# A dense matrix for the first 512 nodes, built in parts, with the wide one-hots on VectorE

## The diff under test

The dense matrix covers 4 tiles (512 nodes) instead of 2. That moves the first edge step that gathers: 35 groups (245 chunks) in each layer are gathered instead of 41 (287), and 24 groups (168 chunks) are built densely instead of 17 (119). A group of the dense build is summed in four parts of 2, 2, 2 and 1 chunks, each with a window of destinations of its own, at most 20 wide (up to 40 for a whole group before). So a wide one-hot has at most 500 columns (1000 before) and one matmul; over the whole build they have 45,250 columns instead of 69,650. Each part is added into the matrix by itself: 96 additions instead of 17, with 24,850 columns in all instead of 9,950. The wide one-hots move from ScalarE (Abs, then Relu) to VectorE (one instruction), the one-hots of the source from VectorE (one instruction) to ScalarE (Abs, then Relu). The build takes 22 edge steps (27 before), and its product with the table is made tile by tile while the build goes on. The blocks of nodes, the loads of the expert weights and their splitting into high and low parts are rescheduled; the split of Wo moves to the start of layer 2. Cut to its core:

```diff
-DT = 2
+DT = 4
 DN = DT * T
...
+PARTS = [(0, 2), (2, 2), (4, 2), (6, 1)]
+NPART = len(PARTS)
+def width(first, n):
+    p = first / E
+    p += 4 * sqrt(p * (1 - p) / E)
+    q = p - n / E * (1 + 4 / sqrt(n))
+    return min(512 // NT, ceil(N * (p * p - max(q, 0.0) ** 2)) + 2)
...
-NS = 8
-DENSE_STEPS = 27
-APPLY_FROM, APPLY_STEPS = 28, 5
-B1 = [(21, 4), (17, 4), (13, 4), (9, 4), (6, 3), (0, 2), (4, 2), (3, 1), (2, 1)]
+NS = 12
+LEAD = 4
+B1 = [(21, 4), (17, 4), (13, 4), (0, 2), (9, 4), (2, 2), (7, 2), (5, 2), (4, 1)]
+K1 = [5, 10, 16, 20, 24, 28, 30, 33, OG]
+DENSE_STEPS = 22
+APPLY = {0: range(12, 15), 1: range(16, 19), 2: range(20, 23), 3: range(23, 26)}
+EARLY_BLOCKS, EARLY_FROM, EARLY_STEPS = 5, 28, 7
-LOW_AT = [1, 1, 6, 7, 28, 29, 30, 31, 34, 35, 36, 37]
+LOW_AT = [3, 4, 5, 6] + [CLOSED + n for n in range(2, 6)]
...
@@ ScalarE
-        def wide_onehots(i):
-                oh = one_hot_d[q % ND][:, 0:w]
-                a.activation(oh, iota_d[:, 0:w], ACT.Abs, bias=nkey[:, q:q + 1]).then_inc(s_dense_abs, 1)
-                act.wait_ge(s_dense_abs, q + 1)
-                a.activation(oh, oh, ACT.Relu, bias=ewd[:, q:q + 1], scale=newd[:, q:q + 1]).then_inc(s_dense_d, 1)
+        def source_onehots(i, c):
+                oh = one_hot_s[q % NS]
+                a.activation(oh, iota[:, :], ACT.Abs, bias=nsrc[:, g, cc:cc + 1]).then_inc(s_dense_abs, 1)
+                act.wait_ge(s_dense_abs, q + 1)
+                a.activation(oh, oh, ACT.Relu, bias=ones2[:, 0:1], scale=-1.0).then_inc(s_dense_s, 1)
...
+        for piece in range(len(LOW_AT), PIECES):
+            split_piece(piece)
         root(NB1 + 2)
...
@@ TensorE
         def dense(n):
-            if c == 0 and g >= 2:
-                pe.wait_ge(s_dense_take, g - 1)
+            if c == first and p >= 2:
+                pe.wait_ge(s_dense_take, p - 1)
             pe.wait_ge(s_dense_d, n + 1)
             pe.wait_ge(s_dense_s, n + 1)
-            w = NT * SLAB[g]
-            ps = (psH_f, psY_f)[g % 2]
-            for first in range(0, w, 512):
-                end = min(w, first + 512)
-                last = q.matmul(ps[:, first:end], one_hot_s[n % NS], one_hot_d[n % ND][:, first:end],
-                                start=c == 0, stop=c == C - 1)
-            last.then_inc(s_dense_used, 1)
+            w = NT * part_width(g, k)
+            q.matmul(psY[:, p % 2, 0:w], one_hot_s[n % NS], one_hot_d[n % ND][:, 0:w], start=c == first,
+                     stop=c == first + count - 1).then_inc(s_dense_used, 1)
...
@@ VectorE
-        def dense_onehots(i):
-                v.tensor_scalar(one_hot_s[n % NS], iota[:, :], smod[:, n:n + 1], None, ALU.is_equal).then_inc(s_dense_s, 1)
+        def wide_onehots(i, c):
+                v.tensor_scalar(one_hot_d[n % ND][:, 0:w], iota_d[:, 0:w], key[:, g, cc:cc + 1], ewd[:, g, cc:cc + 1],
+                                ALU.is_equal, ALU.mult).then_inc(s_dense_d, 1)
...
-        def dense_take(g):
-            dve.wait_ge(s_dense_used, (g + 1) * C)
-            part = dense_A[:, :, ds(start, w)]
-            v.tensor_tensor(part, part, (psH_f, psY_f)[g % 2][:, 0:NT * w].rearrange("p (j d) -> p j d", d=w),
-                            ALU.add).then_inc(s_dense_take, 1)
+        def dense_takes(i, c):
+                if n % C == sum(PARTS[k]) - 1:
+                    dve.wait_ge(s_dense_used, n + 1)
+                    part = dense_A[:, :, ds(bases[k][1], w)]
+                    v.tensor_tensor(part, part, psY[:, p % 2, 0:NT * w].rearrange("p (j d) -> p j d", d=w),
+                                    ALU.add).then_inc(s_dense_take, 1)
...
         for i in range(OG):
-            onehots(0, (i + 1) * C, (i + 2) * C)
-            dense_onehots(i + 1)
-            for g in range(DG):
-                if (g + 1) * C - 1 in dense_chunks(i - 1):
-                    dense_take(g)
+            for c in range(C):
+                onehots(0, (i + 1) * C + c, (i + 1) * C + c + 1)
+                wide_onehots(*next_to(i, c, LEAD))
+                if i + c > 0:
+                    dense_takes(*next_to(i, c, -1))
```

More of the change, by code:

```diff
@@ L100 @@
 TERMS = 64 + NE
-K1 = [DENSE_CLOSED if b == (0, DT) else min(OG, groups_needed(b[0])) for b in B1]
-K2 = [0 if b == (0, DT) else min(OG, groups_needed(b[0])) for b in B2]
+DENSE_BLOCKS = [b for b in B1 if sum(b) <= DT]
+K2 = [0 if sum(b) <= DT else min(OG, groups_needed(max(b[0], DT))) for b in B2]
 assert K1 == sorted(K1) and K2 == sorted(K2)
[L105 to L108, removed]
+assert all(k >= (groups_needed(b[0]) if b[0] >= DT else max(APPLY[sum(b) - 1]) + 2) or k == OG for b, k in zip(B1, K1))
+assert all((TILE_GROUPS[t] * C - 1) * DENSE_STEPS // (DG * C) < APPLY[t][0] for t in range(DT))
+assert max(LOW_AT) < OG
+assert FIRST >= TILE_GROUPS[DT - 2]
+EARLY_TILES = [t for b in B1[:EARLY_BLOCKS] for t in range(b[0], sum(b))]
+EARLY_TILES += [t for t in range(DT - 1) if t not in EARLY_TILES]
+LATE_TILES = [t for b in B1[:-1] for t in range(b[0], sum(b)) if t not in EARLY_TILES]
+LAST_TILES = [t for t in range(B1[-1][0], sum(B1[-1]))]
 AT_CONV, AT_VARIANCE, AT_RSTD, AT_GAIN, AT_X1, AT_X1_RSTD, AT_HNT = range(1, NE)
@@ L129, in reach @@
         return second[e]
-    steps, step = 4 * NE - 2, NE * (k - 1) + e - 1
+    steps, step = 4 * NE - 6, NE * (k - 1) + e - 1
     return min(OCH, second[1] + (OCH - second[1]) * step // steps)
@@ L136, with dense_chunks, part_of, part_width @@
 FILL = 5
-def dense_chunks(i):
-    return range(min(i * DCH // DENSE_STEPS, DCH), min((i + 1) * DCH // DENSE_STEPS, DCH))
+def dense_chunks(i, c):
+    at = [min((i * C + n) * DCH // (C * DENSE_STEPS), DCH) for n in (c, c + 1)]
+    return range(*at)
+def part_of(c):
+    return min(c // 2, NPART - 1)
+def part_width(g, k):
+    return WIDTH[k == NPART - 1][g]
+def next_to(i, c, by):
+    return divmod(i * C + c + by, C)
 def limits():
@@ L154, in limits, with lower_limits @@
     return lim
+def lower_limits():
+    return [float(T * sum(g >= n for n in TILE_GROUPS)) for g in range(G)]
 def runs(values):
@@ L272, in build_inside @@
     low = pre_sb("low", [128, G])
-    dense = pre_sb("dense", [128, 1, DG])
+    parts = pre_sb("parts", [128, 2, DG, NPART])
+    widths = pre_sb("widths", [128, 2, DG, NPART])
     flag = pre_sb("flag", [128, 4])
@@ L278, in build_inside @@
     degf = pre_sb("degf", [128, NT])
+    par_st = pre_sb("par_st", [5 * NE * HALF, 2, 128])
+    par_T = pre_sb("par_T", [128, 2, 5, NE * HALF])
+    dcol = pre_sb("dcol", [128, CH], I32)
+    acol = pre_sb("acol", [128, CH], BF16)
+    bcol = pre_sb("bcol", [128, CH], BF16)
+    wrest = pre_sb("wrest", [128, CH])
+    oh_a = pre_sb("oh_a", [128, CH, 8], BF16)
+    oh_b = pre_sb("oh_b", [128, CH, 16], BF16)
+    ohw = pre_sb("ohw", [128, CH, 8, 3], BF16)
+    ew3 = pre_sb("ew3", [128, CH, 3], BF16)
+    iota_i = pre_sb("iota_i", [128, T], I32)
+    iota_b = pre_sb("iota_b", [128, 16], BF16)
+    iota_pi = pre_sb("iota_pi", [128, 1], I32)
+    iota_p = pre_sb("iota_p", [128, 1])
     xstat = pre_sb("xstat", [128, BT, 6])
@@ L345, in build_inside @@
     s_early = sem("s_early")
-    s_wst_in = [sem(f"s_wst_in{n}") for n in range(2)]
+    s_raw_in = [[sem(f"s_raw_in{t}_{n}") for n in range(NE // 2)] for t in range(3)]
     s_w_hi, s_w_lo = sem("s_w_hi"), sem("s_w_lo")
@@ L380, in build_inside @@
     NB1, NB2 = len(B1), len(B2)
+    SPREAD = [k + 1 < DENSE_STEPS for k in K1]
     norm_before = [sum(n for _, n in (B1 + B2)[:i]) for i in range(NB1 + NB2 + 1)]
@@ L410, in in_groups @@
         return t[:, :].rearrange("p (g c) -> p g c", c=C)
+    A_CLEARS = 5 + ceil((NT * DN - NT * D) / (NT * D // 5))
+    POOL_SET = 12 + sum(len(list(runs(v))) for v in (limits(), lower_limits(), *WIDTH))
     block = ctx.enter_context(nc.Block())
@@ L458, in _, with load_weights @@
         sp.dma_start(gW_sb[:, :, :], gW[1].rearrange("(k p) n -> p k n", p=128)).then_inc(s_gw_in, 16)
[L460 to L465, removed]
+        def load_weights(t):
+            for e in range(NE):
+                sp.dma_start(raw[t][:, e, :, :], (W1, W2, Wo)[t][e].rearrange("(k p) n -> p k n", p=128)
+                             ).then_inc(s_raw_in[t][e // 2], 16)
         def load_normed(b):
@@ L494, in _ @@
         for i in range(OG):
-            for piece in range(2, PIECES):
-                if i == LOW_AT[piece - 2]:
-                    stage_piece(piece)
+            if i == DENSE_STEPS + 1:
+                sp.wait_ge(s_dense_used, DCH)
+                sp.wait_ge(s_dense_take, DG * NPART)
+                load_weights(1)
+            if i == CLOSED + 1:
+                sp.wait_ge(s_apply, len(DENSE_BLOCKS))
+                load_weights(2)
             for b in range(NB1):
@@ L576, in _ @@
             p.tensor_scalar(xb, xb, -FINITE_MAX, FINITE_MAX, ALU.max, ALU.min).then_inc(s_x_clean, 1)
[L577 to L584, removed]
+        for first, end, value in runs(lower_limits()):
+            p.memset(low[:, first:end], value).then_inc(s_pool, 1)
```

(152 more changed lines are left out.)

245 lines of the change are left out of this document (118 added, 127 removed).

## What the kernel has to compute

```python
ew = clip(abs(edge_weight), 1e-6);  deg = segment_sum(ew, dst) + 1;  dis = rsqrt(deg)
h = layernorm(x)
for W, b, g, be in two layers:
    xw  = h @ W
    agg = segment_sum((dis[src] * ew * dis[dst])[:, None] * xw[src], dst) + (dis * dis)[:, None] * xw
    h   = relu(layernorm(agg + b, g, be)) + h
x = x + h
f = layernorm(x)                        # experts: three matmuls each, in fp32
w = softmax(f @ Wr + br)
out = x + sum_e w[:, e] * (relu(bn(relu(bn(f @ W1[e])) @ W2[e])) @ Wo[e] + bo[e])
```

## The kernel as it stood

| | before |
| --- | --- |
| median of 3 runs | 1132.07 us |
| the profiled execution | 1133.44 us, its span 1131.3 us |
| TensorE matmuls busy | 985.9 us (87%) |
| VectorE busy | 779.0 us (69%) |
| ScalarE busy | 612.1 us (54%) |
| GpSimd busy | 610.6 us (54%) |
| indirect gathers | 574, 1007 ns each on GpSimd |
| edge matmuls (L958) | 1148 instructions, 302.4 us |
| mean granted TensorE clock | 0.946 |

### Profiler output for the unedited kernel

The page is one execution under the profiler, slowest core; times in us unless marked ns, Lnnn a source line. Parts: engine busy times, 40 slices in busy tenths (PEclk is TensorE's granted clock), DMA queues, the critical chain, the costliest instruction groups (busy, mean ns, idle before and its releaser), DMA issues.

```text
span 1131.3 us, 15890 instructions
## 1 busy us (share of the span) xinstructions
PE 985.9 (87%) x5203; PEld 805.9 (71%) x5203; DVE 779.0 (69%) x2032; ACT 612.1 (54%) x947; POOL 610.6 (54%) x651
## 2 busy tenths in 40 slices
PE   2942778999999898839789999999999999999898
PEld 1841546576656675628678888888888888887797
DVE  6885675857465757465676886878678687866654
ACT  3735566879997112013545545465554545566564
POOL 7304777777775777646725766567466656200000
PEclk9965899999999987978899999999999999999999
DMA  6209545444434545342313324223322422110000
GB/s 180 95 7 319 165 123 179 140 121 140 122 106 122 176 136 177 111 133 85 103 47 103 99 79 146 61 82 91 114 85 83 141 66 82 41 47 1 19 1 14
DMA packets 69455, 117.16 MB, mean 104 GB/s; under 512 B 11455, under 2 KB 50838, under 8 KB 69374
## 3 DMA queue, kind: packets, MB, share of 16 engines
q0 software_dynamic: 27552, 75.27, 23.0%
q1 hardware_dynamic: 41822, 40.87, 11.4%
HBM read 99.79 MB, written 16.31 MB: 103 GB/s over the span
## 4 chain that ended last, share of the span: by engine, by line
PE 55%; DVE 20%; ACT 7%; POOL 6%; issue 6%; DMA 5%; DVEq 0%; SPq 0%; ACTq 0%; POOLq 0%
PE psH L1073 18%; PE psE L958 13%; PE psY L1073 8%; POOL ring L619 6%; DMA ring<-table,srcs 4%; PE psH L980 4%; PE psY L980 4%; DVE onehot L1438 3%; ACT hid L800 3%; PE psY L985 2%; DVE hid_lo L1655 2%; DVE acc L1719 2%; PE psN L1024 2%; ACT hid_hi L803 1%; DVE stats L1501 1%
## 5 line engine op out<-in xcount | busy, mean ns | idle before, releaser
L619 POOL DMA_INDIRECT ring<-table,srcs x574 | 578.3, 1007 | 328.7 <-issue 171.8
L958 PE MATMUL psE<-ring,onehot 128*128 128x256 f32 x1148 | 302.4, 396 | 65.9 <-DMA ring<-table,srcs 57.8
L958 PEld LDWEIGHTS psE<-ring,onehot 128*128 128x128 f32 x1148 | 214.7, 196 | 134.7 <-issue 91.5
L800 ACT ACTIVATE hid<-psH,hid_b,hid_s 128x512 f32<-128x512 f32 (+2 forms) x224 | 162.8, 727 | 190.1 <-PE psH L1073 169.9
L1655 DVE TENSOR_TENSOR hid_lo<-hid,hid_hi 128x512 fp32r<-128x512 f32 (+2 forms) x224 | 140.1, 633 | 148.9 <-ACT hid_hi L803 148.6
L1438 DVE TENSOR_SCALAR onehot<-iota,dm,ew 128x128 f32<-128x128 f32 x574 | 158.9, 359 | 0.3 <-DVE agg L1406 0.3
L803 ACT ACTIVATE hid_hi<-hid 128x512 fp32r<-128x512 f32 (+2 forms) x224 | 131.3, 586 | 7.3
L1073 PE MATMUL psY<-w_hi,hid_hi 128*128 128x256 f32 x400 | 120.5, 301 | 13.5 <-DVE hid_lo L1655 13.5
L1492 DVE SCALAR_TENSOR_TENSOR agg<-psE,mask_lo,agg 128x256 f32 x82 | 39.4, 481 | 132.2 <-PE psE L958 130.1
L1073 PE MATMUL psY<-w_hi,hid_lo 128*128 128x256 f32 x400 | 113.9, 285 | 0.0
L1073 PE MATMUL psY<-w_lo,hid_hi 128*128 128x256 f32 x400 | 113.8, 284 | 0.0
(11 more groups left out here) (253 smaller groups left out, 1447.2 us busy)
## 6 DMA issues: line engine op xcount, KB each, us to landing
ring<-table,srcs POOLq DMA_INDIRECT x574, 2.8
acc<-in_L_ffn_W SPq DMA_DIRECT2D x16, 256.0 KB, 3.8
hn<-in_x SPq DMA_DIRECT2D x6, 512.0 KB, 7.8
normed<-hn SPq DMA_DIRECT2D x6, 512.0 KB, 3.2
table<-agg SPq DMA_DIRECT2D x6, 512.0 KB, 5.3
h_res<-resid SPq DMA_DIRECT2D x5, 512.0 KB, 5.0
h_res<-normed SPq DMA_DIRECT2D x4, 512.0 KB, 5.6
mid<-table SPq DMA_DIRECT2D x1, 2048.0 KB, 13.1
```

The lines of the kernel that those rows point to most:

```text
L619: p.indirect_dma_start(ring[:, m % RING, :], None, table[layer], bass.IndirectOffsetOnAxis(ap=srcs[:, col:col + 1], axis=0)).then_inc(s_ga ...
L800: a.activation(hid[:, m, 0:w], psH[:, m, 0:w], ACT.Relu, bias=hid_b[:, l, col:col + 1], scale=hid_s[:, l, col:col + 1]).then_inc(s_hid_fre ...
L958: q.matmul(psE[:, m % 2, 0:D], onehot[:, mc % RING, :], ring[:, mc % RING, :], start=c == 0, stop=c == C - 1).then_inc(s_used, 1)
```

## A guess before measuring

Layer 2 was taken as bound by TensorE, layer 1's first 22 steps by VectorE; 1132 us, less 15 in layer 2, less 24 in layer 1, plus 3 of preparation, is near 1096; forecast 1094 us, range 1070 to 1118.

## On the chip

Run time went down by 1.3%.

| | before | after |
| --- | --- | --- |
| median | 1132.71 us (4 runs) | 1117.95 us (4 runs, 1112.96 to 1120.83) |
| ratio of the times | | 0.9865, 95% interval 0.9824 to 0.9905 |
| the profiled execution | 1133.44 us, its span 1131.3 us | 1116.05 us, its span 1114.2 us |
| mean granted TensorE clock | 0.946 | 0.941 |

A forecast was written before the change was run, and what follows sets the result against it.

The forecast's parts named there:

- 37 us less on TensorE for layer 1: Layer 1: edges 18 us less, wide one-hots 41 us less, 50 more products of dense matrix and table 22 us more.
- only 24 us of them: Layer 1: of 37 us less on TensorE, 24 us were counted, as VectorE was to limit the first 22 steps.
- 3 us for the preparation: Preparation: claimed to grow by some 3 us.
- VectorE's terms: Layer 1: wide one-hots 75 us, sources' one-hots 37 us less, additions 27 us more, fewer edges 21 us less; net 44 more.
- The build's matmuls: Layer 1 on TensorE: wide one-hots shrink from 69,650 to 45,250 columns, at 0.43 us for 256, 41 us less.
- The deduction of 13 us: Layer 1: only 24 us of TensorE's 37 us gain were granted, because VectorE was to become the limit.
- VectorE then becomes the limit: First 22 steps of layer 1: most of VectorE's net 44 us more falls there, so it sets the limit.
- about 3 us: Turn between the layers: more products of the dense matrix take back about 3 us of layer 2's gain.
- 18 us in layer 2, nearly all of it on the path: Layer 2: 42 fewer edge chunks at 0.43 us each give back 18 us, nearly all shortening the kernel.
- the reading of one full stretch (198 of 200 us busy): Layer 2: TensorE busy 198 of 200 us from 700, so the layer was taken as bound by TensorE.
- The forecast of the other side: Dense steps: VectorE and TensorE wait at every small addition, stretching them by 44 us, to 1161 us; slower had chance 0.09.

## Afterwards

### Why the prediction was wrong

**The measured outcome and its cause.** The change is 14.8 us faster (1132.7 to 1118.0 us), and 38 were forecast. By the traces, 42 edge chunks fewer in each layer and a smaller dense build shorten the edge stage of layer 1 by 26.7 us and layer 2 by 8.8 us; no run separates the edges from the build in the edge stage. It is no faster for two reasons. The turn between the layers, from the last addition of edges to the start of the experts, grows by 15.8 us: 18 more products of the doubled dense matrix stand in it (8.0 us), and the last block of nodes is ready 14.1 us after the last addition instead of 6.9. And the edges taken from layer 2 had also filled TensorE's waits. With 20 products left out of the turn the changed kernel took 1108.7 us, 9.3 us less. With 42 chunks left out of layer 2 of the kernel before, placed as in the changed kernel, that took 10.1 us less, and not 18; with the rest spread evenly, 16.6 us less.

**Right in size, and partly by luck: the edge stage.** The prediction summed 37 us less on TensorE for layer 1, gave only 24 us of them because VectorE would become the limit, and added 3 us for the preparation; the traces show 26.7 and 2.6. VectorE's terms were right: wide one-hots 70.9 us (75), additions 27.6 us more (27). The 37 us were too many: TensorE's busy time in the stage fell by 30.3 us (336.2 to 305.9). Two terms were off. The build's matmuls went from 140.1 to 110.3 us busy, 30 us and not 41. The prediction priced them by columns alone; against that price a chunk took about 0.2 us more in either kernel (1.18 us for 585 columns, 0.66 for 269), and there are 49 chunks more, which by this estimate makes 10 us. The granted clock of the dense steps also fell from 0.99 to 0.95, so part of them ran at 1.2 instead of 2.4 GHz; no run separates the two. And the second layer needs 50 more products with the dense matrix as well as the first; 32 of these stand in the edge stage (28.6 us of products of layer 2 there, 15.5 before), and the sum has them nowhere. (The busy times of single lines overlap and do not add up to the 30.3 us.) The deduction of 13 us was too large: TensorE's idle time rose by 3.6 us, since the new wait of 23.9 us for the additions came with 13 us less of waiting for gathers.

**Half right: "VectorE then becomes the limit".** Cutting the additions from 40.4 to 18.6 us brought the end of the edge stage only 5.5 us nearer. VectorE, busy 170.9 of 203 us in the dense steps, waits for TensorE as well (35.1 us ahead of the additions). It is a hand-over between two engines, 96 times, and neither sets the pace alone. On the cost of one such addition the Trainium skill, page "VectorE: DVE Perf Modes", section "The TRN2 errata — SBUF-src ops pay a fixed extra latency per instruction", gives (N+151)/0.96 ns for an fp32 addition and advises tiles of 512 elements or more; the trace is near it, with 194 ns for 25 elements (183 ns estimated by the page's formula) and 421 ns for 259 on average (427 estimated).

**Wrong: the turn.** The prediction put "about 3 us" on more products of the dense matrix between the layers. The turn grew by 15.8 us. The step that failed is the count: the second layer's 50 more products are 22 us at the prediction's own 0.43 us, and 18 of them stand in the turn (36 instead of 18, 16.2 us instead of 8.2). Ahead of the last block's transposes there are 32 of them, 14.0 us, instead of 14 in 6.0 us, and that block, once ready, waits 9.1 us for TensorE instead of 0.7. With 20 of them left out, the time from the last addition to the start of the experts fell from 51.4 to 41.9 us. Putting the same work behind the block's transposes gave 0.5 us at the experts' start (506.3 instead of 506.8) and 1116.2 us in all, so the amount is what counts. The other step is a term that the prediction put at nothing, the new order of the blocks of nodes: with the 20 products left out and the block of tiles 5 and 6 taken up one edge step sooner, the same stretch fell from 41.9 to 37.0 us (35.6 in the kernel before). The end of the kernel came only 1.1 us sooner in that run, at a lower granted clock, so what this term costs the whole stays open.

**Wrong: "18 us in layer 2, nearly all of it on the path".** It came to 8.8 us. The step that failed is the reading of one full stretch (198 of 200 us busy) as the state of the whole layer. TensorE is full there because edges stand between an expert's two hidden matmuls and its output, and cover the time until VectorE has hid_lo, the low part of the hidden layer. After the change the edges are used up half way through the fifth block of nodes, and TensorE waits 5.9 us for hid_lo there instead of 1.2: the block lost 12.6 us of TensorE's work and became 7.7 us shorter. With the 42 chunks left out of the kernel before, the same placing gave 10.1 us and the same wait of 5.9 us; an even placing gave 16.6 us and a wait of 0.8 us. These waits are about 5 of the 9 us that are missing; the rest is spread over the other blocks and not explained. The change could not place the edges evenly: a later block of nodes needs 32 of the 35 edge groups early.

**The forecast of the other side** (engines that wait for each other and stretch the dense steps by 44 us) was the right mechanism with far too large a size: the dense steps hold such waits (23.9 us of TensorE for the additions), and the edge stage is still 26.7 us shorter than before.

### What to carry to other kernels

A stage in which an engine is full may be full because filler hides its waits; what a cut in the filler returns is read from the stretches that will have none, not from the full one (of 0.43 us a chunk here, 0.24 came back where the fewer edges ran out early, 10.1 us for 42, and 0.40 where they were spread evenly). Work that is doubled should be counted in every layer that uses it, and above all at the turn between the stages, where a chain of small operations waits behind it and little overlaps (TensorE was busy for 28.7 of the turn's 51.4 us). When one large transfer between two engines becomes many small ones, count the hand-overs, and not only the time of each engine (cutting VectorE's part of 96 hand-overs by 21.8 us shortened the stage by 5.5 us).

### What the runs showed that was not expected

The changed kernel's runs spread by 8 us, and they order by the mean granted clock of TensorE: spans of 1111.1, 1114.2, 1118.0 and 1119.0 us at 0.944, 0.941, 0.939 and 0.936. Four runs are few: with the 20 products left out of the turn, spans of 1102.8, 1105.8, 1108.0 and 1109.0 us had 0.939, 0.939, 0.941 and 0.937, so the mean clock does not explain every difference. One dip of the clock lies in the sixth block of nodes, which has no edges in either kernel. After the change (stretch, its length, busy us and instructions of TensorE's matmuls and weight loads, VectorE, ScalarE and GpSimd, then granted clock, DMA share, GB/s):

```profile
1034.00:1044.00 10.00, 9.11 (x51) 7.66 (x51) 8.15 (x25) 6.77 (x12) 0.00 (x0) 1.00 0.00 1
1044.00:1055.00 11.00, 8.60 (x55) 8.22 (x54) 5.28 (x14) 5.29 (x9) 0.00 (x0) 0.84 0.09 30
```

and the same work before:

```profile
1062.00:1071.00 9.00, 6.60 (x52) 6.36 (x51) 5.17 (x13) 4.80 (x8) 0.00 (x0) 1.00 0.11 38
```

At a mean of 0.84 about a third of the 11 us ran at 1.2 GHz, shortly after TensorE had waited 2.4 us for hid_lo, and the block took 80.2 instead of 78.7 us. In the kernel before this block ran at 1.00 throughout, with the same wait of 2.4 us in the same place, so the wait alone does not decide it; which dips fall into a run was not settled. The Trainium skill, page "TensorE: Matmul & The Clock Gate", section "HAM oscillation — how this bites in real kernels", says that waits put the engine back to half rate and that the work after them starts slow; the dip agrees in kind, and the same block without one shows that it need not happen each time.
